# One ring of three bank pairs for layer 1's maxima and exponentials, with gate and up products over ten steps

**Trace summary.** The page is one execution under the profiler, slowest core; times in us unless marked ns, Lnnn a source line. Parts: engine busy times, 40 slices in busy tenths (PEclk is TensorE's granted clock), DMA queues, the critical chain, the costliest instruction groups (busy, mean ns, idle before and its releaser), DMA issues.

```text
span 756.0 us, 12294 instructions
## 1 busy us (share of the span) xinstructions
PE 648.7 (86%) x4633; PEld 371.6 (49%) x4633; DVE 558.3 (74%) x880; ACT 441.6 (58%) x719; POOL 329.5 (44%) x272
## 2 busy tenths in 40 slices
PE   3549999997799958999997889865988999999785
PEld 2126666766444536667766545433432444444232
DVE  5898999997355469999997247785899889857211
ACT  3838899997212258999997213343224556556673
POOL 5444666663003066666663132522004666542341
PEclk9968999999999989999999989996995899999898
DMA  6500000000000000000000000143200000000000
GB/s 183 145 0 2 1 1 1 2 1 1 1 1 0 0 2 1 1 2 2 1 2 1 2 0 1 42 127 93 75 0 4 1 3 2 1 4 2 32 15 15
DMA packets 17190, 14.51 MB, mean 19 GB/s; under 512 B 6210, under 2 KB 15212, under 8 KB 17132
## 3 DMA queue, kind: packets, MB, share of 16 engines
q1 hardware_dynamic: 17132, 13.73, 6.4%
HBM read 6.19 MB, written 1.05 MB: 10 GB/s over the span
## 4 chain that ended last, share of the span: by engine, by line
PE 42%; DVE 6%; issue 5%; ACT 3%; POOL 3%; SPq 1%; DMA 1%; ACTq 0%; POOLq 0%; DVEq 0%
PE pE L1427 5%; PE pB L1407 3%; PE pC L1281 3%; PE pB L1237 2%; PE pE L1320 2%; PE pA L1383 2%; PE pC L1202 1%; PE pA L1213 1%; PE pE L1206 1%; PE pA L1387 1%; SPq L323 1%; PE pB L1291 1%; PE pE L1262 1%; PE pA L1305 1%; PE pA L1306 1%
## 5 line engine op out<-in xcount | busy, mean ns | idle before, releaser
L372 POOL TENSOR_TENSOR arena<-arena 128x512 f32<-128x512 f32 x64 | 85.3, 1354 | 116.8 <-ACT arena L585 63.1
L381 POOL TENSOR_TENSOR rn<-ss,mhalf 128x16 f32<-128x16 f32 x32 | 104.8, 3275 | 14.5 <-DVE ss L869 11.5
L662 ACT ACTIVATE arena<-pB 128x512 f32<-128x512 f32 x132 | 64.2, 525 | 36.5 <-PE pB L1407 36.3
L446 POOL TENSOR_SCALAR_AFFINE_SELECT arena<-arena 128x256 f32<-128x256 f32 (+1 forms) x96 | 45.8, 502 | 81.4 <-ACT arena L662 57.5
L1281 PEld LDWEIGHTS pC<-arena 128*128 128x128 f32 x512 | 60.5, 193 | 17.2 <-ACT arena L545 17.1
L1281 PE MATMUL pC<-arena 128*128 128x128 f32 x512 | 65.9, 282 | 2.7 <-ACT arena L545 2.6
L1237 PE MATMUL pB<-identf,arena 128*128 128x128 f32 x256 | 37.6, 293 | 25.3 <-DVE arena L905 24.5
L1427 PE MATMUL pE<-arena 128*9 128x256 f32 (+2 forms) x640 | 50.5, 394 | 8.5 <-POOL arena L446 4.6
L1014 DVE TENSOR_REDUCE nm<-pA 128x2 f32<-128x1024 f32 (+1 forms) x64 | 51.0, 817 | 7.2 <-PE pA L1387 6.9
L541 ACT ACTIVATE arena<-pB 64x512 f32<-64x512 f32 x64 | 37.9, 592 | 31.0 <-PE pB L1237 30.5
L522 ACT ACTIVATE arena<-pC,b1e_sb 128x512 f32<-128x512 f32 (+1 forms) x24 | 16.4, 683 | 60.0 <-PE pC L1202 60.0
(11 more groups left out here) (238 smaller groups left out, 1517.4 us busy)
## 6 DMA issues: line engine op xcount, KB each, us to landing
arena<-arena SPq DMA_DIRECT2D x48, 128.0 KB, 2.4
arena<-wqkv SPq DMA_DIRECT2D x2, 768.0 KB, 5.2
x_tok<-x SPq DMA_DIRECT2D x4, 256.0 KB, 3.9
out<-lru_out SPq DMA_DIRECT2D x4, 256.0 KB, 2.3
arena<-w SPq DMA_DIRECT2D x2, 341.0 KB
rope_sb<-rope SPq DMA_DIRECT2D x1, 512.0 KB, 5.1
arena<-wo SPq DMA_DIRECT2D x2, 256.0 KB
arena<-nmT SPq DMA_DIRECT2D x24, 8.0 KB
```

The costliest lines, as they stand in the source:

```text
L372: pool.tensor_tensor(ropeA[:, v].rearrange("p (h d) -> p h d", h=HEADS), raw[:, g % 2, v].rearrange("p (h d) -> p h d", h=HEADS), table[:, ...
L381: pool.tensor_tensor(rn[:, g % 2, :], ss[:, g % 2, :], mhalf[:, :], ALU.pow).then_inc(s("rn_done"), 1)
L446: pool.affine_select(v, v, [[0, v.shape[1]], [1, P]], ALU.is_ge, zero, base=0, channel_multiplier=-1).then_inc(s("e_masked"), 1)
L662: act.activation(slot[:, a, lo:hi], pB[:, a, 0:hi - lo], ACT.Exp).then_inc(s("e_done"), 1)
```

**Timings so far.**

| what | value |
|---|---|
| median of three runs | 752.4 us |
| the profiled execution, time and span | 757.74 us, 756.0 us |
| TensorE (PE) busy | 648.7 us (86%) |
| VectorE (DVE) busy | 558.3 us (74%) |
| ScalarE (ACT) busy | 441.6 us (58%) |
| GpSimd (POOL) busy | 329.5 us (44%) |
| granted TensorE clock, mean | 0.935 |

**Task.**

```python
# layer 0 (gated recurrence plus a two-deep local-attention stack) comes first
xn = layernorm(x)
x = x + attention(xn) + ffn(xn)        # both branches read xn

def ffn(x):                            # w_gate, w_up: (352, 128), w_down: (128, 352)
    gate = fp4_linear(x, w_gate)
    y = fp4_linear(x, w_up)
    h = silu(gate) * y
    return fp4_linear(h, w_down)

def fp4_linear(x, w):                  # blocks of 16: scale by max|x|/6, round to the grid, scale back
    return einsum('bsk,nk->bsn', quant(x), quant(w))
```

**Change tried.** In steps 10 to 31 the three pairs pA, pB and pC form one ring: the three maxima phases take pA, pC, pB and the three exponential phases pB, pA, pC, so that each pair alternates between a maxima phase and an exponential phase. Each phase's exponential becomes one instruction over both banks of its pair (three a step in place of six); steps 32 to 41 had this form already. A score phase waits for the reduction that emptied its pair, a maxima phase for the exponential that emptied its own. The gate and up products of the 16 token tiles lie over steps 0 to 9, one or two a step, and quantisation begins at step 10 in place of 8, with the down product two steps later as well. Two waits are added, since the transposed maxima share pE with the gate products of odd tiles.

```diff
+GATED = [[t for t in range(TILES) if t * LAG // TILES == k] for k in range(LAG)] + [[]] * 64
-QUANT_AT = UNITS
+QUANT_AT = LAG
 TILE_AT = QUANT_AT + 3
...
         def max_pair(k, p):
-            return (pA, pC if k >= UNITS else pB)[(3 * k + p) % 2]
+            if k >= LAG:
+                return (pA, pC, pB)[p]
+            return (pA, pB)[(3 * k + p) % 2]
+
+        def probs_pair(p):
+            return (pB, pA, pC)[p]
...
+                u = (e + LAG - QUANT_AT) // 2 - 1
-                if e % 2 == 0 and e // 2 < UNITS:
-                    quantised_hidden(e // 2)
+                if e % 2 == 0 and 0 <= u < UNITS:
+                    quantised_hidden(u)
...
                 for p, (lo, hi) in enumerate(PHASES):
-                    if e >= TAIL:
-                        act.wait_ge(s("e_ps"), 6 * e + 2 * p + 2)
-                        src = (pB, pA, pC)[p][:, :, 0:hi - lo]
-                        act.activation(slot[:, :, lo:hi], src, ACT.Exp).then_inc(s("e_done"), 2)
-                    for a in range(2) if e < TAIL else ():
-                        act.wait_ge(s("e_ps"), 6 * e + 2 * p + a + 1)
-                        if p == 2 and 0 <= t < TILES:
-                            hidden_copied(t, a)
-                        act.activation(slot[:, a, lo:hi], pB[:, a, 0:hi - lo], ACT.Exp).then_inc(s("e_done"), 1)
+                    act.wait_ge(s("e_ps"), 6 * e + 2 * p + 2)
+                    for a in range(2) if p == 2 and 0 <= t < TILES else ():
+                        hidden_copied(t, a)
+                    act.activation(slot[:, :, lo:hi], probs_pair(p)[:, :, 0:hi - lo], ACT.Exp).then_inc(s("e_done"), 2)
...
-                for i in range(2) if k < UNITS else ():
-                    t = 2 * k + i
+                drain_maxima(k)
+                for t in GATED[k]:
                     act.wait_ge(s("gu_ps"), t + 1)
...
-                        if i >= 2 and k < UNITS:
-                            hidden_values(2 * k + i - 2)
-                if k == UNITS:
+                        for t in GATED[k][i - 2:i - 1] if i >= 2 else ():
+                            hidden_values(t)
+                if k == LAG:
                     dve.wait_ge(s("up_mul"), TILES)
                     dve.memset(pE[:, 0, :], 0.0).then_inc(s("pv_zero"), 1)
...
-                bank = ((pB, pA, pC)[p] if e >= TAIL else pB)[:, a, :]
+                bank = probs_pair(p)[:, a, :]
...
                     pe.wait_ge(s("nm_l"), b + 1)
+                    if b == 0:
+                        pe.wait_ge(s("up_mul"), GATED[k][-1] + 1)
...
-                    if u in (1, 3) and k < UNITS:
-                        t = 2 * k + u // 2
+                    for t in GATED[k][u // 2:u // 2 + 1] if u % 2 else ():
                         if t >= 2:
                             pe.wait_ge(s("up_mul"), t - 1)
+                        if k > 8:
+                            pe.wait_ge(s("nmT_done"), 1)
...
-                        if k == UNITS and p == 0:
+                        if k == LAG and p == 0:
                             pe.wait_ge(s("up_mul"), TILES)
-                        if 3 * k + p >= 2:
-                            pe.wait_ge(s("m_done"), 4 * k + (-1, 0, 1)[p])
-                        if p == 1 and 0 <= k - TILE_AT - 2 < TILES:
-                            pe.wait_ge(s("down_added"), k - TILE_AT - 1)
+                        if k <= LAG and 3 * k + p >= 2 and not (k == LAG and p == 2):
+                            pe.wait_ge(s("m_done"), 4 * k + (-1, 0, 1)[p] if k < LAG else 4 * k)
+                        if e >= 1 or e == 0 and p == 2:
+                            pe.wait_ge(s("e_done"), 6 * e + (-2, 0, 2)[p])
                         query_scores(k, p)
...
                     if probs and u % 2 == 0:
                         p = u // 2
+                        if maxima:
+                            pe.wait_ge(s("m_done"), 4 * k + (0, 1, 3)[p])
+                        else:
+                            if e == TAIL:
+                                pe.wait_ge(s("m_done"), 4 * PAIRS1)
+                            pe.wait_ge(s("e_done"), 6 * e - 4 + 2 * p)
+                        if p == 0 and 0 <= k - TILE_AT - 2 < TILES:
+                            pe.wait_ge(s("down_added"), k - TILE_AT - 1)
                         for a in range(2):
-                            if e > TAIL:
-                                pe.wait_ge(s("e_done"), 6 * e + 2 * p - 4)
-                            elif e == TAIL:
-                                pe.wait_ge(s("e_done"), 6 * e)
-                                pe.wait_ge(s("m_done"), 4 * PAIRS1)
-                            elif 6 * e + 2 * p + a >= 2:
-                                pe.wait_ge(s("e_done"), 6 * e + 2 * p + a - 1)
                             key_scores(e, p, a)
```

More of the change, by code:

```diff
@@ L642, in hidden_copied @@
                         act.wait_ge(s("down_ps"), t - 1)
-                    act.activation(hqT[:, t % 2, 0:2, :].rearrange("p k t -> p (k t)"), pB[:, 0, 256:512], ACT.Copy)
+                    act.activation(hqT[:, t % 2, 0:2, :].rearrange("p k t -> p (k t)"), probs_pair(2)[:, 0, 256:512], ACT.Copy)
                 else:
-                    act.activation(hqT[0:96, t % 2, 2, :], pB[0:96, 1, 256:384], ACT.Copy).then_inc(s("hqT_done"), 1)
+                    act.activation(hqT[0:96, t % 2, 2, :], probs_pair(2)[0:96, 1, 256:384], ACT.Copy).then_inc(s("hqT_done"), 1)
             def exponentials_causal(e):
@@ L674, in _ @@
                         act.wait_ge(s("up_mul"), t - 1)
-                    act.activation(sg[:, i, :], (pC, pE)[i][:, 0, 0:I1], ACT.Silu).then_inc(s("silu_done"), 1)
-                drain_maxima(k)
+                    act.activation(sg[:, t % 2, :], (pC, pE)[t % 2][:, 0, 0:I1], ACT.Silu).then_inc(s("silu_done"), 1)
                 drain_values(e)
```

**Effect.** Run time went up by 0.69%.

The changed kernel takes 762.9 us (median of 17 runs) beside 758.3 us for the kernel before in the same sessions (17 runs; the 752.4 us above come from the first three of them). The ratio is 1.0069, 95% interval 1.0049 to 1.0089, about 5 us slower. Ratios here are of fast runs alone and not quotients of the medians; one of the 17 runs, 803.3 us at a lower clock, stays out of them. The profiled executions differ by 4.5 us, 760.5 against 756.0 us of span.

The account below looks back on a forecast made before the run. TensorE was taken to set most of the mixed steps' time, VectorE the first ones. From 752.4 us, minus 3 (MLP moves), minus 8 (waits for exponentials), plus 3 (new coupling), came 744 us, range 731 to 757.

Parts of the forecast that it names:

- the named rival: Scores wait for reductions in 22 mixed steps, VectorE then for maxima: 0.6 us a step lost, 762 us; no own chance given.
- The wait for pB's exponentials: Probability scores no longer queue behind one pair's exponentials: 12.7 us of waits, two thirds on TensorE's path, 8 us gained.
- The new coupling: Second score phase needs the first maxima reduced, and the next step's maxima need exponentials: 3 us lost.
- ScalarE's exponentials: Fewer, larger exponentials on ScalarE were taken to lie off the path; no time was counted.
- Quantisation to steps 24 and 25: Quantisation of steps 8 and 9 moves where VectorE has room; with spread gate and up products, 3 us gained.
- The hole ahead of step 10: TensorE's idle time before step 10, 5.96 of 10 us busy, should shrink: 3 of roughly 4 us lost counted as gain.
- VectorE limits the first mixed steps: In the first of steps 10 to 31 VectorE was taken as the limit, busy 9.63 of 10 us.

**Why the prediction was wrong.**

The forecast was 744 us; the changed kernel took 762.9 us, ratio 1.0069. Of the 18.9 us between them 5.9 us are the starting point: 752.4 us was the median of three runs, and over 17 the kernel before took 758.3 us. The other 13 us are the terms: a gain of about 8 us was forecast, a loss of about 5 us came. The 762 us of the named rival (scores that wait for reductions) come close partly by luck, for counted from 752.4 us they mean a loss of some 10 us, twice the real one; its cause holds for part of the loss.

**The main cause.** The ring took little off TensorE's path and added waits to it. It costs some 3 us in place of the 5 us gained by forecast: with the ring alone, the MLP where it was before, the ratio is 1.0037, and with the ring alone taken out of the change it is 1.0026 in place of 1.0069. In steps 13 to 24 the ring took 1.4 us off the time in which TensorE's products are busy and added 3.1 us of idle time: 2.1 us in which the first scores wait for VectorE to empty pB, and 1.0 us more ahead of the transposes of the maxima. The two moves of the MLP (gate products over ten steps, later quantisation) make up the rest, some 2 us, where a gain of 3 us was forecast.

**The wait for pB's exponentials, taken at 8 us: the step that failed.** The forecast took two thirds of 12.7 us of waits, which were recorded on the weight loads, to lie on TensorE's path. In steps 13 to 24 of the kernel before 7.0 us of these waits stand, but the products idle only 31.82 - 30.82 + 44.93 - 44.11 = 1.8 us in 76.75 us, by the busy time of the two halves of this stretch, and 1.6 us of that is a wait for GpSimd's parts of the maxima:

```profile
590.63:622.45 31.82, 30.82 (x267) 13.62 (x269) 28.24 (x47) 17.63 (x43) 18.25 (x27) 0.96 0.01 3
622.45:667.38 44.93, 44.11 (x391) 20.70 (x386) 37.13 (x63) 25.10 (x62) 29.87 (x37) 1.00 0.01 1
```
```profile
PEld pB L1407 <- ACT arena L662: 7.0, 16, 0.8
PE pE L1470 <- POOL nm_parts L433: 1.6, 2, 0.8
```

The loads had run ahead and waited while earlier products still streamed. Here loads wait 0.43 us and the products behind them, which would show a wait in brackets, do not:

```profile
604.66 0.12 PEld L1407 LDWEIGHTS pB<-arena 64*128 64x128 bf16 x4 [0.43 <-ACT arena L662]
604.67 0.40 PE L1407 MATMUL pB<-arena 64*128 64x128 bf16 x4
```

A busy time also holds what stalls are modelled inside it, so the idle time alone is not the whole price. Two kernels that differ in the ring alone give it: the one with both moves of the MLP and no ring, then the changed kernel, in the same steps and at nearly the same clock:

```profile
591.63:622.52 30.89, 29.79 (x259) 12.76 (x263) 28.23 (x47) 16.55 (x41) 18.96 (x29) 0.95 0.01 3
622.52:667.45 44.93, 44.12 (x391) 20.70 (x387) 39.27 (x67) 25.09 (x62) 29.83 (x37) 1.00 0.01 1
```
```profile
590.04:622.28 32.24, 29.39 (x261) 12.83 (x265) 28.48 (x46) 16.89 (x28) 18.61 (x28) 0.95 0.01 3
622.28:667.60 45.32, 43.13 (x391) 20.43 (x387) 40.71 (x68) 23.93 (x41) 29.91 (x38) 1.00 0.01 1
```

The ring made the products' busy time 72.5 us in place of 73.9, where two thirds of the 7.0 us would have been 4.7, and their idle time 5.0 us in place of 1.9. So these steps took 77.6 us for 75.8.

**The new coupling, charged 3 us: right in kind and near in size, wrong in place.** The forecast looked at the second score phase, which needs the first reduction, and at maxima that need exponentials; the latter idled TensorE 1.7 us between 575 and 712 us. The dearest wait was that of the first phase, which needs pB, and so the last reduction of the step before and the addition of its down product, both behind quantisation on VectorE: up to 1.9 us at a time, 4.0 us between 588 and 668 us. With one quantisation operation moved behind that reduction this wait fell to 0.5 us and the kernel took 761.5 us, ratio 1.0042, whose interval overlaps that of the change. Steps 13 to 24 were no shorter, 77.7 us, but ran at a lower granted clock in their first half, 0.89 for 0.95. So what the wait alone costs stays open, as does why the transposes of the maxima, with the ring, idle 2.6 us in place of 1.6.

The ring also moved the load of ScalarE's table for the exponential. In the three kernels without the ring it ran in ScalarE's idle time; in all five with the ring it stands behind the wait for the first scores, and the first exponential comes 1.28 us later, after which TensorE waits 0.98 us in the changed kernel. After and before:

```profile
575.09 1.28 ACT L665 ACT_TABLE_LOAD   x1 [5.03 <-PE pB L1409]
```
```profile
566.39 1.28 ACT L662 ACT_TABLE_LOAD   x1
```

The forecast left ScalarE's exponentials off the path. Why the load moved is not shown.

**Quantisation to steps 24 and 25, where VectorE has room: counted on the wrong engine.** VectorE did have room, but the quantised tiles are transposed and multiplied by TensorE some steps later. The work on two tiles left steps 11 to 13 for steps 27 to 29, where TensorE had no room (14.12 of 14.21 us busy before). These three steps took 17.4 to 17.7 us in all four kernels with the later quantisation and 13.9 to 14.2 us in all four without: 3.5 us in the changed kernel. Steps 10 to 12 paid 1.8 us of that back. With this move alone the ratio was 1.0022, interval 0.9996 to 1.0048, not clear of no change.

**The hole ahead of step 10, where both moves were to gain 3 us: it moved.** From 560 us to the start of step 10 TensorE idled 5.40 us before and 5.44 us after; steps 0 to 12 took 61.6 us for 62.5, a gain of 0.9 us. Steps 0 to 9 themselves took 46.0 us for 45.1. The maxima must still be transposed into pE, which the gate products of odd tiles now use until step 9, so the transposes wait for them. The transposes, then the copy that the DMA reads, on TensorE and ScalarE after and before:

```profile
566.98 0.38 PE L1474 MATMUL pE<-identb,nm_parts 128*48 128x128 bf16 x4 [1.31 <-DVE arena L996]
567.40 0.59 ACT L644 ACTIVATE nmT<-pE 48x512 bf16<-48x512 bf16 x1 [1.67 <-PE pE L1474]
```
```profile
565.34 0.40 PE L1470 MATMUL pE<-identb,nm_parts 128*48 128x128 bf16 x4
565.78 0.59 ACT L636 ACTIVATE nmT<-pE 48x512 bf16<-48x512 bf16 x1 [4.00 <-PE pE L1470]
```

The copy starts 1.6 us later, and step 10, which waits for the DMA, begins 1.5 us later; 0.35 us of either stood already at step 0, whose first scores began at 527.51 us in place of 527.16.

**One reading of the rows.** That VectorE limits the first mixed steps was read from 9.63 of 10 us, but that stretch, 550 to 560 us, lies ahead of step 10, and TensorE was busy 10.00 of 10 in it. The statement holds by another stretch: from 570 to 580 us VectorE was busy 9.93 and TensorE 7.60 of 10.

**Steps 25 and 26, not forecast.** They took 15.0 us for 12.5: TensorE waited 1.79 us for the DMA of the maxima (0.63 before), and the granted clock then stood at 0.50 for some 3 us. Whether the change brings this is not shown: the later quantisation alone had it (14.9 us), but both moves without the ring (13.1 us) and the changed kernel with one VectorE operation moved (12.8 us) did not.

**What to carry to other kernels.**

A wait recorded on the weight loads is not a wait of the products: here 7.0 us of it stood beside 1.8 us of idle products, and taking it away shortened their busy time by 1.4 us. Look at the products' idle time in the same stretch, and at what ended it, before summing waits. When work moves to steps in which its first engine has room, follow it to the engine that uses its result, and price it there. Before two in-order engines share buffers in a ring, see what stands ahead of the releasing operation in its queue: here the reduction that emptied pB stood behind quantisation.

**What the runs showed of the hardware.**

A small VectorE operation took eight times its length while GpSimd worked. In the changed kernel a clamp of 128x44 took 0.17 us with GpSimd idle; in the ring alone the same operation took 1.39 us, from 602.44 to 603.83 us, and ended 0.04 us after GpSimd's addition did. The lines of the two, each with the engine's name:

```profile
577.60 0.17 DVE L764 TENSOR_SCALAR qsc<-qam 128x44 f32<-128x44 f32 x1
```
```profile
602.11 1.68 POOL L365 TENSOR_TENSOR arena<-arena 128x704 f32<-128x704 f32 x1
602.44 1.39 DVE L764 TENSOR_SCALAR qsc<-qam 128x44 f32<-128x44 f32 x1
```

The operation stands ahead of the last reduction in its step, and so of the ring's first scores. The Trainium skill ("SBUF — State Buffer", section "Who interferes with whom") states that VectorE and GpSimd share a port pair, and that with a VectorE instruction in a two-port mode, which a tensor_scalar can enter, whichever of the two issues first has the pair for its whole instruction and the other is blocked meanwhile. The two lines agree, 1.39 us against 0.17; which mode the clamp ran in, the trace does not show.

After idle times of like length the granted clock fell in one execution and not in another. In the changed kernel TensorE idled 1.30 us ahead of the transposes at 615.21 us and the clock stood at 1.00 from 616 to 618 us; with one VectorE operation moved it idled 1.29 us ahead of those at 614.52 us, and the clock stood at 0.51.
